# The conditioner's denominator in a PSUM bank, one accumulator for all down products, one bank for the first expert product

## The chip, the cores and the metric

The kernel runs on one core of one Trainium2 chip. The metric is the device time of one execution in microseconds (us); lower is better. A core has five engines with an instruction queue each: TensorE (PE, matrix products, results in PSUM), VectorE (DVE), ScalarE (ACT), GpSimd (POOL, no use of PSUM here) and SyncE (SP, which here issues nearly all DMAs). They run side by side and wait for each other by semaphores. PSUM has eight banks of 128 partitions x 512 fp32 numbers; a matrix product here fills one bank.

## The reference

Two layers over x (4 batches x 512 tokens x 512 channels), each with a conditioner and a feed-forward part:

```
# conditioner, per batch and channel, over time t
ek = exp(min(k, 30));  ekv = ek * v                       # k = v = fside
nf, df = forward scans  a = a * decay + ekv,  b = b * decay + ek
nb, db = the same scans in reverse
num = nf + nb - ekv + exp(u + k) * v
den = df + db - ek + exp(u + k)
y   = sigmoid(x) * (num / max(den, 1e-8)) * (0.8 + 0.2 * tf)
# layer 0: MXFP8 feed-forward, q() rounds blocks of 32 to scaled fp8
h = silu(q(y) @ q(gate_w).T) * (q(y) @ q(up_w).T)         # 512 -> 2048
x = x + q(h) @ q(down_w).T                                # 2048 -> 512
# layer 1: eight experts of rank 128, top 2 of a softmax router on y
x = x + sum_e combine[:, e] * (y @ Wa[e] @ Wb[e])
```

## The kernel before, in words

**Work.** Every fp32-grade product is split into fp16 high and low halves and done as three products, so a 512-wide product over 512 (or four times 128) rows is 12 matmuls of 128x512 (`split_product`). Layer 0 has 64 steps (batch b, quarter q of the 2048 hidden channels, tile i of 128 tokens). A step needs a gate product into `ps_gate`, an up product into `ps_up`, and later a down product into `ps_o[k % 2]`. The down products of one (b, i) that follow each other form a group k (`GROUPS`, 32 of them; in batch 0 each step is its own). A group accumulates in its bank; then VectorE adds the bank to `x_res` (`sum_x1`, L1066). Gate waits for `s_silu` (ScalarE has read the gate bank), up waits for `s_h` (VectorE's `product`, L1036, has read the up bank).

**Order.** One list of 128 units (`UNITS`: 48 weight tiles "w", 16 tiles of y "y", 64 hidden tiles "h") drives all engines: each engine's program loops over the unit number u and emits what stands for u, with fixed lags. A unit is normalised (GpSimd L555), rounded to fp8 by adding and subtracting a constant (ScalarE L715 writes it into `ps_o[2]`, VectorE L1023 and L1029 use it), dequantised (GpSimd L561), split (L708, L566), and turned by TensorE (weights) or by a DMA transpose (y, h). `ps_o[3]` holds the decay factors and the block maxima. In one u TensorE emits gate, then down, then up. VectorE emits rounding of unit u - 2, the h product, maximum, scale, inverse, then the conditioner pieces of this u. `SUMS` puts `sum_x1` into the u after that of the group's last down product.

**Conditioner.** 32 chunks j (eight sets of four chunks c of 128 channels): 0 to 3 before batch 0; 4 to 7 beside batch 0; up to 23 beside batches 0 to 3; 24 to 31 beside the experts. Each goes through stages on VectorE: `cond_a1` (forward scan of the denominator, L936), `cond_a2` (forward scan of the numerator, L946; reverse scan of the denominator into the buffer e, L952), `cond_a3` (denominator L960; reverse scan of the numerator L963; numerator L968), ScalarE's reciprocal by Ln and Exp (`inverse_of`, L672 to L676), then `cond_b` or `base_b` (L998 for layer 0, and `quotient`: L983, L986, L991). e, ekv and the other chunk buffers lie in SBUF (`chunk_buffers`): L960, L983, L986, L991 and L998 each read two SBUF operands. GpSimd makes ekv and eu*f (L573, L579).

**Experts.** 32 expert steps g = (b, e). TensorE: `first` (y @ Wa[e], 12 matmuls, into `ps_gate` or `ps_up` by turns), `spread` (the combine weights, turned into `ps_t`), `second` (m @ Wb[e], into `ps_o[0..3]`). ScalarE copies the spread weights (L770); VectorE scales the first product (`expert`, L1140); ScalarE makes the high half (L778) and GpSimd the low half (L583) for `second`. In step g TensorE emits first(g + 1), which waits for the scaling of g - 1, before second(g - 1); in steps with a conditioner chunk (even g up to 14) the spread comes after both, in others between them. `logits` (L1351) and `norms` (L1358) are the router's.

## Time and profile before

| | |
|---|---|
| time, median of 3 | 1008.34 us (1007.86 to 1008.77) |
| the profiled execution | 1008.49 us, span 1006.8 us |
| TensorE (PE) busy | 834.1 us, 83% of the span |
| VectorE (DVE) busy | 798.9 us, 79% |
| ScalarE (ACT) busy | 567.9 us, 56% |
| GpSimd (POOL) busy | 553.9 us, 55% |
| mean granted clock of TensorE | 0.95 of full speed |

The page of the profile also follows the chain of work that ended last: 51% of it is TensorE, 20% VectorE, 11% ScalarE, 9% issue. Shares over the whole span mix stages with different limits, so the rows below are mostly of one stage each. "Idle before" is the time in which an engine stood still just ahead of an instruction, with the instruction that released it behind the arrow. Line numbers (L1066) are those of the kernel before.

### The profile page before, as it was taken

The numbers are of one execution on the slowest core, as the hardware profiler recorded it, in microseconds if no ns is written. First come the engines' busy times: TensorE is split into PE (matmuls) and PEld (weight loads), VectorE is DVE, ScalarE is ACT, GpSimd is POOL, SyncE is SP. The second block draws the span as 40 slices with busy tenths as digits, with TensorE's granted clock in tenths as the row PEclk, the third lists the DMA queues.
The fourth block names the chain that finished last, engine by engine and source line by source line (L and its number), as shares of the span: only waits on it lengthen the run. The fifth ranks groups of instructions, "written<-read, shape, count | busy, mean of one in ns | idle before, by whom it ended". The sixth has DMA issues, their size and how long they took to land.

```text
span 1006.8 us, 11862 instructions
## 1 busy us (share of the span) xinstructions
PE 834.1 (83%) x3920; PEld 417.6 (41%) x3920; DVE 798.9 (79%) x1251; ACT 567.9 (56%) x869; POOL 553.9 (55%) x467
## 2 busy tenths in 40 slices
PE   2224687877787999999999999999878968978998
PEld 1112343433343444444444444454334634634554
DVE  6997599898989998899888898877946798696221
ACT  6655546557577665666656676556526437535321
POOL 3445676757676666566566676563634624641421
PEclk9999989879899999999999999999989788788999
DMA  6121322314141262222422242222742002001011
GB/s 209 32 94 32 85 62 74 77 49 85 42 136 22 63 177 52 56 63 63 126 63 63 63 95 53 53 43 63 198 112 87 26 17 84 1 0 43 1 42 42
DMA packets 113453, 69.22 MB, mean 69 GB/s; under 512 B 89072, under 2 KB 93168, under 8 KB 112752
## 3 DMA queue, kind: packets, MB, share of 16 engines
q1 hardware_dynamic: 107616, 63.22, 24.7%
q10 hardware_dynamic: 5776, 5.24, 1.7%
q8 instruction: 31, 0.51, 0.2%
q14 instruction: 30, 0.25, 0.1%
HBM read 39.08 MB, written 8.39 MB: 47 GB/s over the span
## 4 chain that ended last, share of the span: by engine, by line
PE 51%; DVE 20%; ACT 11%; issue 9%; POOL 5%; DMA 3%; SPq 0%; DVEq 0%; ACTq 0%; POOLq 0%
PE ps_up L1245 15%; PE ps_gate L1245 14%; PE ps_o L1245 10%; PE ps_o L1389 5%; DVE ps_o L1047 2%; DVE qp L1023 2%; POOL qp L555 2%; PE ps_m L1351 2%; POOL qp L561 2%; DVE fwd_d L936 2%; DMA f_nat<-in_fside_BxSxS_dram 1%; DVE src L1036 1%; PE ps_t L1252 1%; ACT L860 1%; POOL split L566 1%
## 5 line engine op out<-in xcount | busy, mean ns | idle before, releaser
L561 POOL TENSOR_TENSOR qp<-qp,scale 128x512 f32<-128x512 f32 x128 | 134.1, 1047 | 187.9 <-DVE qp L1029 187.6
L555 POOL TENSOR_TENSOR qp<-src,rinv 128x512 f32<-128x512 f32 x128 | 152.5, 1191 | 89.2 <-DVE rinv L1060 87.2
L1245 PE MATMUL ps_gate<-wg,yT 128*128 128x512 f16 x768 | 189.5, 400 | 5.2 <-ACT silu L723 3.2
L1245 PE MATMUL ps_up<-wu,yT 128*128 128x512 f16 x768 | 177.6, 381 | 8.0 <-DVE src L1036 8.0
L1245 PE MATMUL ps_o<-wd,hx 128*128 128x512 f16 x768 | 178.8, 383 | 5.0 <-DMA hx<-split 4.9
L715 ACT ACTIVATE ps_o<-qp 128x512 f32<-128x512 f32 x128 | 76.8, 600 | 112.4 <-DVE qp L1029 111.8
L1245 PEld LDWEIGHTS ps_gate<-wg,yT 128*128 128x128 f16 x768 | 78.4, 103 | 99.1 <-issue 19.0
L1245 PEld LDWEIGHTS ps_up<-wu,yT 128*128 128x128 f16 x768 | 74.9, 98 | 98.1 <-DVE src L1036 11.5
L1245 PEld LDWEIGHTS ps_o<-wd,hx 128*128 128x128 f16 x768 | 75.5, 99 | 95.1 <-DMA hx<-split 6.9
L566 POOL TENSOR_TENSOR split<-qp,split 128x512 f16<-128x512 f32 x80 | 101.7, 1271 | 8.6 <-ACT split L708 8.5
L1047 DVE TENSOR_REDUCE ps_o<-src 128x16 f32<-128x512 f32 x128 | 88.3, 690 | 17.1 <-ACT src L730 12.0
L583 POOL TENSOR_TENSOR wd<-qp,wd 128x512 f16<-128x512 f32 x32 | 42.6, 1330 | 103.2 <-ACT wd L778 103.2
L1023 DVE SCALAR_TENSOR_TENSOR qp<-ps_o,qp 128x512 f32<-128x512 f32 x128 | 85.4, 667 | 10.0 <-ACT ps_o L715 9.8
L1029 DVE SCALAR_TENSOR_TENSOR qp<-ps_o,qp 128x512 f32<-128x512 f32 x128 | 88.5, 692 | 4.4
L1389 PE MATMUL ps_o<-wu,wd 128*128 128x512 f16 x384 | 87.8, 379 | 0.0
L708 ACT ACTIVATE split<-qp 128x512 f16<-128x512 f32 x80 | 50.3, 629 | 40.2 <-POOL qp L561 40.1
L1036 DVE SCALAR_TENSOR_TENSOR src<-ps_up,silu 128x512 f32<-128x512 f32 x64 | 43.7, 683 | 23.2 <-PE ps_up L1245 23.1
L778 ACT ACTIVATE wd<-qp 128x512 f16<-128x512 f32 x32 | 20.0, 626 | 63.0 <-DVE qp L1140 63.0
L860 ACT ACT_TABLE_LOAD x43 | 55.2, 1283 | 0.8
L1389 PEld LDWEIGHTS ps_o<-wu,wd 128*128 128x128 f16 x384 | 37.6, 98 | 40.8
L723 ACT ACTIVATE silu<-ps_gate 128x512 f32<-128x512 f32 x64 | 37.9, 593 | 23.1 <-PE ps_gate L1245 22.8
L770 ACT ACTIVATE silu<-ps_t 128x512 f32<-128x512 f32 x32 | 19.0, 593 | 51.2 <-PE ps_t L1369 51.2
(205 smaller groups left out, 1416.2 us busy)
## 6 DMA issues: line engine op xcount, KB each, us to landing
f_nat<-in_fside_BxSxS_dram SPq DMA_DIRECT2D x6, 1024.0 KB, 6.2
src<-in_L_ffn_gate_w_dram SPq DMA_DIRECT2D x16, 256.0 KB, 2.6
x_nat<-in_x_dram SPq DMA_DIRECT2D x4, 1024.0 KB, 8.2
x_res<-in_x_dram SPq DMA_DIRECT2D x16, 256.0 KB, 2.7
src<-in_L_ffn_up_w_dram SPq DMA_DIRECT2D x16, 256.0 KB, 2.7
src<-in_L_ffn_down_w_dram SPq DMA_DIRECT2D x16, 256.0 KB, 3.1
x_dram<-x_res SPq DMA_DIRECT2D x16, 256.0 KB, 2.8
x_nat<-x_dram SPq DMA_DIRECT2D x3, 1024.0 KB, 5.3
```

Source lines behind the costliest of these rows:

```text
L555: nc.gpsimd.tensor_tensor(blocks(qp[:, u % 4, :]), blocks(src[:, u % 4, :]), spread(rinv[:, u % 4, :]), ALU.mult).then_inc(s_qp, 1)
L561: nc.gpsimd.tensor_tensor(at, at, spread(scale[:, u % 4, :]), ALU.mult).then_inc(s_deq, 1)
L566: nc.gpsimd.tensor_tensor(split[:, n % 3, 1, :], qp[:, u % 4, :], split[:, n % 3, 0, :], ALU.subtract).then_inc(s_lo, 1)
L708: nc.scalar.activation(split[:, n % 3, 0, :], qp[:, u % 4, :], ACT.Copy).then_inc(s_hi, 1)
L715: nc.scalar.activation(constant_of(u), qp[:, u % 4, :], ACT.Abs, scale=1.0 / DOWN20 - 1.0).then_inc(s_rc, 1)
L860: nc.scalar.preload_act_table_set("natural_log_exp_and_others")
L1023: v.scalar_tensor_tensor(out=q, in0=constant_of(u), scalar=LEAST, in1=q, op0=ALU.max, op1=ALU.add).then_inc(s_qt, 1)
L1029: v.scalar_tensor_tensor(out=q, in0=constant_of(u), scalar=LEAST, in1=q, op0=ALU.max, op1=ALU.subtract).then_inc(s_nq, 1)
L1036: v.scalar_tensor_tensor(out=src[:, u % 4, :], in0=ps_up[:, :], scalar=-(2.0 ** (KH - KY - KW)), in1=silu[:, g % 2, :], op0=ALU.mult, op1= ...
L1047: v.tensor_reduce(amax[:, u % 2, :], blocks(src[:, u % 4, :]), AX.X, ALU.max, apply_absolute_value=True).then_inc(s_amax, 1)
L1245: ins = t.matmul(bank_, lhs(a, k), rhs(c, k), start=first and k == 0 and n == 0, stop=last and k == nk - 1 and n == 2)
L1389: ins = t.matmul(ps_o[i][:, :], mT[:, a, e % 4, P * i:P * i + P], wb[:, c, e, :], start=e == 0 and n == 0, stop=e == NE - 1 and n == 2)
```

## The change

The denominator of every chunk goes to a PSUM bank: `ps_gate` and `ps_o[1]` by turns for chunks 0 to 3, `ps_o[1]` for 4 to 23, `ps_up` for 24 to 31. For chunks 0 to 3 the reverse scan of the numerator and the numerator go to `ps_up`. All down products share `ps_o[0]`; in one u TensorE emits gate, up, down; the sum of a group is emitted in the u of its last down product, behind the conditioner pieces, and a group's first down product waits for the previous group's sum. Every first expert product goes to `ps_gate` and waits for the scaling of the step before it (g for g + 1); it is emitted last in its step, behind `second`, the spread and the norms.

```diff
-    SUMS = {u + 1: GROUP_OF[n] for u, n in DOWNS.items() if GROUPS[GROUP_OF[n]][3] == n}
+    SUMS = {u: GROUP_OF[n] for u, n in DOWNS.items() if GROUPS[GROUP_OF[n]][3] == n}
...
+        def denominator_of(j, c):
+
+            if j < KC:
+                return (ps_gate, ps_o[1])[c % 2][:, :]
+            if j < KC * (NB + 2):
+                return ps_o[1][:, :]
+            if j >= KC * (NB + 2):
+                return ps_up[:, :]
+            return chunk_buffers(j, c)[0]
+
+        def numerator_of(j, c):
+
+            if j < KC:
+                return ps_up[:, :], ps_up[:, :]
+            return chunk_buffers(j, c)[3], num[:, :]
...
-                inverse_of(j, chunk_buffers(j, c)[0])
+                inverse_of(j, denominator_of(j, c))
...
-                v.tensor_tensor_scan(e[:, ::-1], dd, fwd_d[:, ::-1], ini[:, 1:2], ALU.mult, ALU.add).then_inc(s_cd, 1)
+                if j >= KC:
+                    dve.wait_ge(s_ce, j * NCE)
+                elif j >= 2:
+                    dve.wait_ge(s_ce, (j - 1) * NCE)
+                v.tensor_tensor_scan(denominator_of(j, c)[:, ::-1], dd, fwd_d[:, ::-1], ini[:, 1:2], ALU.mult, ALU.add).then_inc(s_cd, 1)
...
-                v.scalar_tensor_tensor(out=e, in0=e, scalar=k, in1=eu_,
+                v.scalar_tensor_tensor(out=den, in0=den, scalar=k, in1=eu_,
...
-                e = chunk_buffers(j, c)[0]
+                e = denominator_of(j, c)
...
-                v.scalar_tensor_tensor(out=x_res[:, i, :], in0=ps_o[k % 2][:, :], scalar=2.0 ** -(KH + KW),
+                v.scalar_tensor_tensor(out=x_res[:, i, :], in0=ps_o[0][:, :], scalar=2.0 ** -(KH + KW),
...
-                v.scalar_tensor_tensor(out=ms[:, e % 4, :], in0=ps_e[e % 2][:, :], scalar=2.0 ** -KM,
+                v.scalar_tensor_tensor(out=ms[:, e % 4, :], in0=ps_gate[:, :], scalar=2.0 ** -KM,
...
-                if g == GROUPS[k][2] and k >= 2:
-                    pe.wait_ge(s_x1, k - 1)
+                if g == GROUPS[k][2] and k >= 1:
+                    pe.wait_ge(s_x1, k)
...
-                if e < 2 and isinstance(b, int) and b == 0:
-                    pe.wait_ge(s_silu if e == 0 else s_h, 16 * NB)
+                if b or e:
+                    pe.wait_ge(s_m, b * NE + e)
                 else:
-                    pe.wait_ge(s_m, b * NE + (e - 1))
...
-                if 1 < after < NB * NE:
-                    if after % NE == 0:
-                        pe.wait_ge(s_ylo, (b + 2) * KC)
-                    first(after // NE, after % NE)
-                late = g in LATE["f"]
-                if late and g:
+                if g:
                     second((g - 1) // NE, (g - 1) % NE)
...
                 if following and e == NE - 1:
                     spread(b + 1, 0)
+                if 0 < after < NB * NE:
+                    if after % NE == 0:
+                        pe.wait_ge(s_ylo, (b + 2) * KC)
+                    first(after // NE, after % NE)
...
+                if u in UPS:
+                    product("up", UPS[u])
                 if u in DOWNS:
                     down(DOWNS[u])
-                if u in UPS:
-                    product("up", UPS[u])
```

## Rows read from the trace of the kernel before

**Rows 1.** The page's first line: span and instructions of the profiled execution.
```profile
span 1006.8 us, 11862 instructions
```

**Rows 2.** Busy time by stage: stretch, its length, engines' busy us, TensorE's clock, DMA.
```profile
0.00:83.00 83.00, 21.52 (x73) 13.00 (x74) 71.26 (x106) 49.65 (x76) 34.46 (x37) 1.00 0.32 105
...
100.00:330.00 230.00, 176.82 (x793) 86.08 (x792) 198.17 (x359) 139.67 (x234) 152.81 (x140) 0.90 0.29 70
330.00:700.00 370.00, 365.88 (x1779) 176.10 (x1778) 324.45 (x497) 236.51 (x348) 230.93 (x194) 1.00 0.31 72
...
754.00:908.00 154.00, 125.33 (x592) 70.22 (x592) 122.64 (x157) 78.85 (x116) 71.18 (x44) 0.87 0.11 36
908.00:1006.80 98.80, 92.61 (x468) 48.60 (x468) 31.27 (x57) 32.59 (x50) 26.66 (x22) 0.96 0.09 33
```

**Rows 3.** Timeline, 47 to 83 us: start, duration, engine, line, operation.
```profile
47.83 1.59 POOL L579 TENSOR_TENSOR wg<-wu,wg 128x512 f32<-128x512 f32 x1
48.34 1.63 DVE L986 SCALAR_TENSOR_TENSOR wu<-wu,rd 128x512 f32<-128x512 f32 x1
...
81.06 0.69 DVE L986 SCALAR_TENSOR_TENSOR wu<-wu,rd 128x512 f32<-128x512 f32 x1
```

**Rows 4.** The page's groups: count, busy us, mean ns, idle before.
```profile
L1023 DVE SCALAR_TENSOR_TENSOR qp<-ps_o,qp 128x512 f32<-128x512 f32 x128 | 85.4, 667 | 10.0 <-ACT ps_o L715 9.8
```

**Rows 5.** Groups of VectorE's instructions, 0 to 83 us.
```profile
L983 DVE SCALAR_TENSOR_TENSOR wu<-wu,rd 128x512 f32<-128x512 f32 x4 | 6.6, 1641 | 0.0
...
L986 DVE SCALAR_TENSOR_TENSOR wu<-wu,rd 128x512 f32<-128x512 f32 x4 | 4.7, 1162 | 0.1
L968 DVE SCALAR_TENSOR_TENSOR num<-wg,kb 128x512 f32<-128x512 f32 x4 | 4.0, 991 | 1.0 <-DVE wg L963 0.6
L960 DVE SCALAR_TENSOR_TENSOR wu<-wu,kb 128x512 f32<-128x512 f32 x4 | 3.6, 900 | 0.0
L998 DVE SCALAR_TENSOR_TENSOR num<-th,num 128x512 f32<-128x512 f32 x4 | 3.5, 882 | 0.0
```

**Rows 6.** The same groups, 100 to 300 us.
```profile
L983 DVE SCALAR_TENSOR_TENSOR eku<-eku,rd 128x512 f32<-128x512 f32 x4 | 2.8, 708 | 3.5 <-ACT rd L676 3.5
```

**Rows 7.** Timeline, two down products and the start of VectorE's next step.
```profile
150.73 2.75 PE L1245 MATMUL ps_o<-wd,hx 128*128 128x512 f16 x12
...
152.22 0.63 DVE L1023 SCALAR_TENSOR_TENSOR qp<-ps_o,qp 128x512 f32<-128x512 f32 x1
...
197.41 2.75 PE L1245 MATMUL ps_o<-wd,hx 128*128 128x512 f16 x12
...
198.46 0.63 DVE L1023 SCALAR_TENSOR_TENSOR qp<-ps_o,qp 128x512 f32<-128x512 f32 x1
```

**Rows 8.** Groups of VectorE's instructions, 754 to 908 us.
```profile
L986 DVE SCALAR_TENSOR_TENSOR wu<-wu,rd 128x512 f32<-128x512 f32 x7 | 11.5, 1639 | 0.2
...
L991 DVE SCALAR_TENSOR_TENSOR y_two<-num,ncb,wu 128x512 f32<-128x512 f32 x7 | 10.2, 1452 | 0.8
...
L983 DVE SCALAR_TENSOR_TENSOR wu<-wu,rd 128x512 f32<-128x512 f32 x7 | 6.2, 890 | 4.0 <-ACT rd L676 4.0
```

**Rows 9.** Timeline, 780 to 799 us, around the router's logits.
```profile
780.75 6.97 PE L1351 MATMUL ps_m<-rw,y_two 128*128 128x9 f32 x32 [1.11 <-issue]
...
794.84 0.60 ACT L770 ACTIVATE silu<-ps_t 128x512 f32<-128x512 f32 x1 [6.64 <-PE ps_t L1369]
...
798.03 0.69 DVE L977 TENSOR_SCALAR wu<-wu 128x1024 f32<-128x1024 f32 x1 [6.34 <-ACT wu L668]
```

**Rows 10.** Timeline of TensorE, 905 to 930 us.
```profile
910.77 1.12 PE L1252 MATMUL ps_m<-ident,x_nat 128*128 128x128 f32 x4 [4.45 <-ACT hx L788]
911.68 5.31 PE L1245 MATMUL ps_gate<-wd,wg 128*128 128x512 f16 x12
```

**Rows 11.** Timeline, one expert step of the tail.
```profile
990.72 0.69 DVE L1140 SCALAR_TENSOR_TENSOR qp<-ps_gate,silu 128x512 f32<-128x512 f32 x1 [4.92 <-ACT silu L770]
...
992.15 1.15 POOL L583 TENSOR_TENSOR wd<-qp,wd 128x512 f16<-128x512 f32 x1 [4.46 <-ACT wd L778]
```

More of the change, by code:

```diff
@@ L942, in cond_a2 @@
                 at = j * NCD
-                e, _, _, ekv_ = chunk_buffers(j, c)
+                ekv_ = chunk_buffers(j, c)[3]
                 dd = decay(layer, j, c, b)
@@ L951, in cond_a2 @@
                 dve.wait_ge(s_cd, at + 1)
-                v.tensor_tensor_scan(e[:, ::-1], dd, fwd_d[:, ::-1], ini[:, 1:2], ALU.mult, ALU.add).then_inc(s_cd, 1)
+                if j >= KC:
[3 more added lines that the diff above has]
+                v.tensor_tensor_scan(denominator_of(j, c)[:, ::-1], dd, fwd_d[:, ::-1], ini[:, 1:2], ALU.mult, ALU.add).then_inc(s_cd, 1)
             def cond_a3(layer, j, c, b):
                 at = j * NCD
-                e, f_, eu_, ekv_ = chunk_buffers(j, c)
+                _, f_, eu_, _ = chunk_buffers(j, c)
+                den = denominator_of(j, c)
+                back, num_ = numerator_of(j, c)
                 dd = decay(layer, j, c, b)
@@ L959, in cond_a3 @@
                 dve.wait_ge(s_cd, at + 3)
-                v.scalar_tensor_tensor(out=e, in0=e, scalar=k, in1=eu_,
+                v.scalar_tensor_tensor(out=den, in0=den, scalar=k, in1=eu_,
                                        op0=ALU.mult, op1=ALU.add).then_inc(s_cd, 1)
                 dve.wait_ge(s_ini, j * 2 + 2)
-                v.tensor_tensor_scan(ekv_[:, ::-1], dd, fwd_n[:, ::-1], ini[:, 0:1], ALU.mult, ALU.add).then_inc(s_cd, 1)
-                dve.wait_ge(s_pu, j * NPU + 2)
                 if j:
                     dve.wait_ge(s_ce, j * NCE)
+                v.tensor_tensor_scan(back[:, ::-1], dd, fwd_n[:, ::-1], ini[:, 0:1], ALU.mult, ALU.add).then_inc(s_cd, 1)
+                dve.wait_ge(s_pu, j * NPU + 2)
                 dve.wait_ge(s_cd, at + 5)
-                v.scalar_tensor_tensor(out=num[:, :], in0=ekv_, scalar=k, in1=f_,
+                v.scalar_tensor_tensor(out=num_, in0=back, scalar=k, in1=f_,
                                        op0=ALU.mult, op1=ALU.add).then_inc(s_cd, 1)
@@ L1219, in _ @@
                     cond_a2(j // NB, j * KC + c, c, j % NB)
+                if u in SUMS:
+                    sum_x1(SUMS[u])
                 if u in ROWS:
@@ L1413, in expert_step @@
                     logits(b + 1)
-                if 1 < after < NB * NE:
-                    if after % NE == 0:
-                        pe.wait_ge(s_ylo, (b + 2) * KC)
-                    first(after // NE, after % NE)
-                late = g in LATE["f"]
-                if late and g:
+                if g:
                     second((g - 1) // NE, (g - 1) % NE)
-                if late:
+                if g in LATE["f"]:
                     j, c = LATE["f"][g]
@@ L1425, in expert_step @@
                     spread(b, e + 1)
-                if g and not late:
-                    second((g - 1) // NE, (g - 1) % NE)
                 if following and e == AT_NORMS:
@@ L1463, in _ @@
                     spread(0, 0)
-                if u == LASTS + 17:
-                    first(0, 1)
             pe.wait_ge(s_wlo, 8)
```

12 lines of the change are left out of this document (5 added, 7 removed).

## The prediction

> **What bounds the kernel now.** I read the stage table first [rows 2], because one average hides four limits. From 0 to 83 us (first batch's conditioner) VectorE is busy 71.26 of 83.00 us and TensorE 21.52: VectorE bounds. From 100 to 330 us (weights streamed beside batch 0) VectorE is busy 198.17 of 230, TensorE 176.82 at a granted clock of 0.90: a loop of both. From 330 to 700 us TensorE is busy 365.88 of 370 at clock 1.00: it alone bounds. From 754 to 908 us (first half of the experts, with eight more conditioner chunks) VectorE is busy 122.64 of 154 and TensorE's clock is 0.87. After 908 us TensorE bounds again, 92.61 of 98.80.
>
> Then I read the VectorE groups by line. The same line takes very different times. L986 took 1.63 us while GpSimd's L579 ran and 0.69 us when alone [rows 3]. Both read two SBUF operands. An instruction with one PSUM operand doesn't show it: L1023 averages 667 ns over 128 [rows 4], all over the kernel and beside a busy GpSimd. So the denominator's move to PSUM is worth the difference, wherever VectorE is the bound. This is what I price.
>
> **Part 1, first stage (0 to 83 us).** Of each chunk, L960, L983 and L986 now work on a PSUM operand, and for these four chunks L968 and L998 too. I take 0.69 us for each, the value of L986 alone, 0.02 us above L1023. From [rows 5]: L983 6.6 - 2.8 = 3.8; L986 4.7 - 2.8 = 1.9; L968 4.0 - 2.8 = 1.2; L960 3.6 - 2.8 = 0.8; L998 3.5 - 2.8 = 0.7. Sum 8.4 us. VectorE is the bound, but a reciprocal from ScalarE may now be late at a place or two, so I take 7.8 (bounds 5 and 8.4). The added waits on the previous quotient cost nothing: in VectorE's program the previous chunk's quotient (stage b) stands ahead of the step that waits.
>
> A scan that writes PSUM is nowhere in the trace. L1023 with and L986 without a PSUM operand differ by 0.02 us, so I bound it by 0.1 us either way for each scan, 1.6 us for the 16 chunks on the path, and take 0. The trace has no VectorE instruction that reads and writes one PSUM bank; I bound it by L1023 (0.67 us) and, above, by the 0.90 us mean of L960 [rows 5], say half of the way, 0.79, and take 0.69; the upper bound would cost 64 x 0.1 = 6.4 us over the four instructions of 16 chunks.
>
> The Trainium skill, "VectorE: DVE Perf Modes", section on the TRN2 errata, speaks against the change: it gives a PSUM source 120 cycles of fixed cost and an SBUF source 58, at 0.96 GHz 65 ns more for each instruction. By it four instructions in the 16 chunks on the path would give back an estimated 4.1 us. The trace does not agree: L1023 at 667 ns and L986 alone at 690 ns [rows 3, 4]. I go by the trace.
>
> **Part 2, batch 0 (100 to 330 us).** Here the contended lines are already quick: L983 takes 708 ns [rows 6]. I count no gain. But there is a cost. The sum into x_res (L1066) moves from the next step to the end of the step whose down product it reads, and VectorE stops for that product. The product that starts at 150.73 us runs 2.75 us, to 153.5, while VectorE had finished that step at 152.2 and gone on to L1023 [rows 7]: 1.2 us of stall, behind which stand the rounding of the next unit, GpSimd's dequantisation and TensorE's transposes. I compared all eleven down products of 100 to 300 us this way: five end after VectorE's step (1.2, 1.5, 1.7, 1.4, 0.6; the second pair of [rows 7] is the 1.7, 200.2 against 198.5), six before it. Sum 6.4 us. ScalarE's in-order queue carries such a delay on, and idle VectorE time nearby takes some of it. I take +5 (bounds 0 and 10).
>
> **Part 3, the dense middle (330 to 754 us).** VectorE is relieved here too, but TensorE has only 370 - 365.88 = 4.1 us of idle time in 330 to 700 [rows 2]: the gain is hidden beneath it. The order gate, up, down instead of gate, down, up is the same cycle turned: an up product still has two products between it and its predecessor, so the wait for L1036 (which reads the up bank) has the same slack. Down products get 2.59 us more for their transposed input. The wait of a group's first down product for the previous sum is covered: it stands behind an up product that waits for an L1036 issued after that sum. Where down follows up in the same step VectorE may stop for it (by at most one product, 2.75 us, at a place; TensorE has its next two products to do meanwhile). I take -3 for 300 to 700, of which 1.5 is the last contended chunk before TensorE becomes the bound, and 0 for 700 to 754: the last chunk's relief stands against the last down groups, which now need the sum before them.
>
> **Part 4, experts with conditioner (754 to 908 us).** From [rows 8], seven chunks at 0.69 us: L986 11.5 - 4.8 = 6.7; L991 10.2 - 4.8 = 5.4; L983 6.2 - 4.8 = 1.4; together 13.5. L960 would add 1.2, but its steps are paced by ScalarE's queue: I count none. L991 reads the denominator as its second operand; its other one stays in SBUF, so it too loses the pair.
> The new order in a step gives more. Around the router's logits VectorE waited 6.34 us at L977 for an exponential, which stood behind the copy at 794.84 us, behind a spread that followed the logits (780.75 + 6.97 = 787.7), an expert's first product and a second one [rows 9]. From 787.7 to 794.8 are 7.1 us for first, second (2.75 each at full clock), spread and a part at the lower clock. The first product now comes after the spread: about 2.4 us less, twice (g = 4 and 12): 4.7. Sum 18.2; I take 17, since with one bank the first product waits for the scaling L1140 of this step and not the one before.
> What that costs: between two L1140 VectorE has 6 to 12 us of other work here, longer than one product, so the bank is no limit. What is lost is TensorE's lead of one product when the PE-bound tail begins (2.75 us), and the 4.45 us that it stood idle there before [rows 10] gives it back.
>
> **Part 5, the tail (908 us on).** A step is first 2.59, second 2.59, spread 0.43. L1140 takes 0.69 us behind the first product, and TensorE meanwhile has a second product and a spread, 3.0 us: no stall. The low half that the second product needs (L1140 starts at 990.72, GpSimd's L583 ends at 993.30 [rows 11]: 2.6 us) has a whole step. I take 0.
>
> **Sum.** -7.8 + 5 - 3 + 0 - 17 + 0 = -22.8. The profiled execution took 1008.49 us (span 1006.8 [rows 1] and 1.7 around it), the median of three is 1008.34, so it stands for them: 1008.49 - 22.8 = 985.7; I say 986.
>
> **Rivals.**
> A, slower: the tail's clock. At 911.68 us, behind idle time, a first product took 5.31 us [rows 10] instead of 2.75: the lower of the clock's two levels. In the last 15 steps TensorE now waits in each step for L1140, where before it never did. If this leaves it idle and the clock falls, each of 30 products costs 5.31 - 2.75 = 2.56 us more. For half of them: 15 x 2.56 = 38, that is 1024. It decides from 9 products on (22.8 / 2.56, with the rest as forecast). For: single bank, no lead. Against: the 3.0 us of cover. Chance 0.10.
> B, the relief is hidden in the experts also: ScalarE's queue or the logits pace the steps, half of 17 comes, and the stalls of part 2 cost 10. -7.8 + 10 - 3 - 8.5 = -9.3: 999. For: ScalarE waits at several places there. Chance 0.17.
> C, the change doesn't do what it says: a PSUM operand beside an SBUF one still stalls behind GpSimd in these lines. Then +5 - 4.7 and little else: 1008.5, within 0.2%. Against: L1023. Chance 0.05.
> D, larger: no stall in batch 0, all L960s pay, a shorter first stage keeps the clock up: -8.4 - 6 - 24 = -38: 970. Chance 0.10.
> The forecast, as 976 to 995: chance 0.58.
>
> About 0.2% (2 us) is what a measurement can tell from no change. Faster 0.84, same 0.04, slower 0.12. Range 972 to 1003.
>
> **What would show it.** Means of L960, L983, L986 and L991 near 0.69 us in every stage; the first gate product about 8 us earlier; VectorE waiting for ps_o at the sum some 5 to 10 times, over 1 us each, between the first gate product and the dense middle; that middle as long as before; the stretch of 754 to 908 us, from the first L1140 to the 17th, some 17 us shorter; tail steps of 5.6 us. I am wrong in part 1 or 4 if the means come down and the stages don't, in part 2 if the waits are there and that stretch is not longer, and A holds if first products of the tail take 5 us.

## The result, and the profile after

The kernel after takes 999.26 us (median; 997.84 to 1002.53), the kernel before 1008.56 us beside it. By the medians that is 9.3 us faster; the ratio is 0.9899, its interval 0.9853 to 0.9945. The forecast was 22.8 us faster. The profiled executions differ by about the same amount (998.81 against 1008.49 us; spans 997.1 against 1006.8 [rows 1]), so the two traces can be laid side by side. (Of the experiments below, down_first and first_only had one disturbed execution each, the profiled one, of 2956.9 and 2173.4 us: their times are medians of the other three, and no row of theirs is shown.)

The page of the kernel after: VectorE has lost 47.6 us of work (751.3 us against 798.9), which is what the change was for. Below it are three groups of the same page, which answer to what I had not priced.

```profile
span 997.1 us, 11894 instructions
...
PE 836.2 (84%) x3920; PEld 412.2 (41%) x3920; DVE 751.3 (75%) x1251; ACT 564.1 (57%) x869; POOL 530.5 (53%) x467
...
L1267 PE MATMUL ps_up<-wu,yT 128*128 128x512 f16 x768 | 183.1, 390 | 18.5 <-DVE src L1059 17.8
...
L1046 DVE SCALAR_TENSOR_TENSOR qp<-ps_o,qp 128x512 f32<-128x512 f32 x128 | 85.6, 669 | 11.3 <-ACT ps_o L731 11.3
...
L1089 DVE SCALAR_TENSOR_TENSOR x_res<-ps_o,x_res 128x512 f32<-128x512 f32 x32 | 21.9, 685 | 46.2 <-PE ps_o L1267 45.9
```

VectorE stood still for 46.2 us ahead of the sum into x_res (L1089, the old L1066), and TensorE for 18.5 us ahead of up products. In the kernel before the second number is 8.0 us, and before the sum it is 10.4 us.

Where the time went is seen best with the same events in several traces. "h n" is the start of the n-th h product (L1036, after L1059), "g n" that of the n-th scaling in the expert part (L1140, after L1162). The first column is the kernel before, in us from the start of its span; the others say how much later (+) or earlier (-) the event is, each from the start of its own span. The kernels beside "after" are experiments, told below.

```
event  before   after  ends_only  sums_next  order_only  sum_early  both_two_banks
h0      110.4    -9.5      -9.1       -8.9        +0.5       -0.1            +0.2
h15     329.6    -3.3      -9.5      -10.1        +0.2       +7.4            +8.0
h32     465.5    +0.8      -9.6      -11.5        -0.1       +7.1           +12.3
h48     600.6    -0.2     -10.2      -12.7        +4.1       +7.6           +14.7
h60     702.4   +11.8     -10.2       -6.2        +7.5       +9.5           +25.3
g0      753.7   +10.4     -11.6       -6.5        +7.5       +9.7           +25.0
g4      786.4    +8.9     -13.0       -8.0        +7.5       +9.7           +25.0
g6      811.6    +1.9     -18.4      -15.4        +7.6       +9.9           +26.2
g16     907.5    -8.9     -31.3      -27.9        +7.6       +9.9           +26.3
end    1006.8    -9.7     -30.4      -27.0        +7.6      +10.0           +26.7
```

The column "after" alone says most. The first stage gave 9.5 us, from g0 to g16 the experts gave 19.3 (+10.4 to -8.9). Between h0 and g0 19.8 us were lost, where I had counted +5 and -3. Two executions of the same instructions differ too: the run order_late below is the kernel before up to unit step 103, and yet it is 2.2 us ahead of it at h15, h32 and h40. So a difference of some 2 us between two columns says little from h15 on.

The same instructions in the first stage of the kernel after (groups of VectorE, 0 to 74 us; the answers to [rows 5]):

```profile
L990 DVE SCALAR_TENSOR_TENSOR ps_up<-ps_up,kb,wg 128x512 f32<-128x512 f32 x4 | 3.0, 758 | 0.5
L1021 DVE SCALAR_TENSOR_TENSOR num<-th,ps_up 128x512 f32<-128x512 f32 x4 | 2.6, 651 | 0.0
L972 DVE TENSOR_TENSOR_SCAN ps_o<-ps_o,ini,fwd_d 128x512 f32<-128x512 f32 x2 | 2.6, 1278 | 0.1
...
L982 DVE SCALAR_TENSOR_TENSOR ps_o<-ps_o,kb,wu 128x512 f32<-128x512 f32 x2 | 1.4, 714 | 0.0
...
L1008 DVE SCALAR_TENSOR_TENSOR ps_o<-ps_o,rd 128x512 f32<-128x512 f32 x2 | 1.4, 698 | 0.1
```

and beside the experts (764 to 899 us; answers to [rows 8]):

```profile
L1013 DVE SCALAR_TENSOR_TENSOR y_two<-num,ncb,ps_up 128x512 f32<-128x512 f32 x7 | 5.2, 748 | 0.8
L1008 DVE SCALAR_TENSOR_TENSOR ps_up<-ps_up,rd 128x512 f32<-128x512 f32 x7 | 4.9, 700 | 0.2
L1005 DVE SCALAR_TENSOR_TENSOR ps_up<-ps_up,rd 128x512 f32<-128x512 f32 x7 | 4.9, 697 | 3.4 <-ACT rd L692 3.4
```

L1008 (the old L986) fell from 1162 and 1639 ns to about 700, L1013 (L991) from 1452 to 748. The prices of single instructions were right to within 0.07 us (the dearest is L990, the old L968, with 758 ns for the 690 that I had taken). What failed is the middle of the kernel.

### The profile page after: what moved, and what is told of

Read it like the earlier page. It is cut to its first block, busy times and chain, and to the rows that moved or that the text cites. A ratio compares the mean times of both kernels' runs of the same rounds, so it can differ in the third digit from the quotient of the medians.

```text
span 997.1 us, 11894 instructions
## 1 busy us (share of the span) xinstructions
PE 836.2 (84%) x3920; PEld 412.2 (41%) x3920; DVE 751.3 (75%) x1251; ACT 564.1 (57%) x869; POOL 530.5 (53%) x467
## 4 chain that ended last, share of the span: by engine, by line
PE 48%; DVE 18%; issue 11%; ACT 8%; POOL 8%; DMA 1%; POOLq 0%; ACTq 0%; DVEq 0%
PE ps_gate L1267 15%; PE ps_up L1267 11%; PE ps_o L1267 11%; PE ps_o L1410 5%; POOL qp L577 3%; POOL qp L571 2%; DVE qp L1046 2%; DVE src L1059 2%; DVE ps_o L1070 2%; POOL split L582 1%; DVE fwd_n L962 1%; PE ps_m L1274 1%; PE ps_m L1372 1%; DVE fwd_d L952 1%; PE ps_t L1390 1%
## 5 line engine op out<-in xcount | busy, mean ns | idle before, releaser
L1267 PE MATMUL ps_up<-wu,yT 128*128 128x512 f16 x768 | 183.1, 390 | 18.5 <-DVE src L1059 17.8
L1267 PE MATMUL ps_gate<-wg,yT 128*128 128x512 f16 x768 | 193.6, 406 | 4.4 <-ACT silu L739 2.4
L571 POOL TENSOR_TENSOR qp<-src,rinv 128x512 f32<-128x512 f32 x128 | 144.7, 1131 | 95.7 <-DVE rinv L1083 94.0
L582 POOL TENSOR_TENSOR split<-qp,split 128x512 f16<-128x512 f32 x80 | 92.8, 1160 | 17.2 <-ACT split L724 17.1
L1046 DVE SCALAR_TENSOR_TENSOR qp<-ps_o,qp 128x512 f32<-128x512 f32 x128 | 85.6, 669 | 11.3 <-ACT ps_o L731 11.3
L1410 PE MATMUL ps_o<-wu,wd 128*128 128x512 f16 x384 | 92.9, 394 | 0.1
L1052 DVE SCALAR_TENSOR_TENSOR qp<-ps_o,qp 128x512 f32<-128x512 f32 x128 | 88.5, 691 | 4.4
L1162 DVE SCALAR_TENSOR_TENSOR qp<-ps_gate,silu 128x512 f32<-128x512 f32 x32 | 21.9, 685 | 51.1 <-PE ps_gate L1267 50.9
L1059 DVE SCALAR_TENSOR_TENSOR src<-ps_up,silu 128x512 f32<-128x512 f32 x64 | 43.7, 682 | 19.7 <-PE ps_up L1267 18.8
L1089 DVE SCALAR_TENSOR_TENSOR x_res<-ps_o,x_res 128x512 f32<-128x512 f32 x32 | 21.9, 685 | 46.2 <-PE ps_o L1267 45.9
```

What stands on the lines that cost most here:

```text
L571: nc.gpsimd.tensor_tensor(blocks(qp[:, u % 4, :]), blocks(src[:, u % 4, :]), spread(rinv[:, u % 4, :]), ALU.mult).then_inc(s_qp, 1)
L582: nc.gpsimd.tensor_tensor(split[:, n % 3, 1, :], qp[:, u % 4, :], split[:, n % 3, 0, :], ALU.subtract).then_inc(s_lo, 1)
L1046: v.scalar_tensor_tensor(out=q, in0=constant_of(u), scalar=LEAST, in1=q, op0=ALU.max, op1=ALU.add).then_inc(s_qt, 1)
L1052: v.scalar_tensor_tensor(out=q, in0=constant_of(u), scalar=LEAST, in1=q, op0=ALU.max, op1=ALU.subtract).then_inc(s_nq, 1)
L1059: v.scalar_tensor_tensor(out=src[:, u % 4, :], in0=ps_up[:, :], scalar=-(2.0 ** (KH - KY - KW)), in1=silu[:, g % 2, :], op0=ALU.mult, op1= ...
L1267: ins = t.matmul(bank_, lhs(a, k), rhs(c, k), start=first and k == 0 and n == 0, stop=last and k == nk - 1 and n == 2)
```

## The experiments

All times are medians; ratios are to runs of the kernel before on the same chip. A ratio and a difference of two medians can disagree by 2 to 3 us.

| kernel | us | ratio [95% interval] |
|---|---|---|
| after | 999.3 | 0.9899 [0.9853, 0.9945] |
| ends_only | 979.1 | 0.9687 [0.9651, 0.9724] |
| sums_next | 980.5 | 0.9693 [0.9650, 0.9736] |
| order_only | 1015.8 | 1.0063 [1.0042, 1.0084] |
| sum_early | 1018.6 | 1.0086 [1.0057, 1.0115] |
| both_two_banks | 1035.0 | 1.0262 [1.0231, 1.0293] |
| wait_only | 1029.6 | 1.0221 [1.0203, 1.0239] |
| down_first | 984.6 | 0.9766 [0.9735, 0.9797] |
| order_late | 1011.5 | 1.0028 [1.0013, 1.0044] |
| order_early | 1012.3 | 1.0036 [1.0020, 1.0052] |
| late_sbuf | 986.9 | 0.9790 [0.9764, 0.9816] |
| late_two_banks | 988.3 | 0.9784 [0.9756, 0.9812] |
| first_only | 1000.9 | 0.9922 [0.9904, 0.9941] |
| late_old_order | 1038.8 | 1.0289 [1.0254, 1.0324] |
| sum_ahead | 983.5 | 0.9762 [0.9735, 0.9789] |
| hyb_a | 977.5 | 0.9704 [0.9683, 0.9725] |
| hyb_b | 978.4 | 0.9701 [0.9681, 0.9721] |

### Is the loss in the middle, and is it the early sum?

**ends_only**: the kernel after, but chunks 4 to 23 in SBUF, two accumulators, gate, down, up, and the sum one step later.

```diff
-            if j < KC * (NB + 2):
-                return ps_o[1][:, :]
...
-    SUMS = {u: GROUP_OF[n] ...
+    SUMS = {u + 1: GROUP_OF[n] ...
...
-                split_product(ps_o[0][:, :], ...
+                split_product(ps_o[k % 2][:, :], ...
```

> Changed against the kernel after: the denominators of chunks 4 to 23 are back in SBUF, the down products use two accumulators by turns, TensorE's order is gate, down, up and the sum into x_res stands in the step after, as in the kernel before. Only the first stage (chunks 0 to 3) and the expert part keep the change. Theory S (VectorE stops in the step for its own down product, in the middle of the kernel): both ends keep their gains, -9.8 us at the first h product and -19.3 us from the first to the 17th scaling of the expert part, and the middle costs nothing: 1008.3 - 29 = 979 us, between 976 and 984. Rival M (the middle gives back whatever the first stage gains, whatever its own form, since something else paces it): 1008.3 - 19.3 = 989 us.

Measured 979.1 us. The column of the table keeps -9.1 to -10.2 from h0 to h60: nothing is lost in the middle, and rival M falls. (The expectation's -9.8 us at the first h product is -9.5 when both traces are counted from the start of their span.)

**sums_next**: the kernel after, only the sum at its old place in VectorE's program.

```diff
-    SUMS = {u: GROUP_OF[n] ...
+    SUMS = {u + 1: GROUP_OF[n] ...
...
+                if u in SUMS:
+                    sum_x1(SUMS[u])
                 if u in COND["b"]:
```

> Changed against the kernel after: only the place of the sum into x_res in VectorE's program. It is emitted in the step after that of its group's last down product, ahead of the conditioner pieces, as in the kernel before; one accumulator and the order gate, up, down stay. Theory S (VectorE stops for the down product of its own step): the roughly 5 us of batch 0 and 15 us of the dense middle come back, 999.3 - 20 = 979 us, up to 985 if TensorE's wait for the single accumulator costs a little. Rival A1 (the single accumulator is what costs): the wait is moved to TensorE, so it stays at 999 us or gets slower, up to 1005.

Measured 980.5 us. The place of one instruction in VectorE's program was worth 18.8 us, with the single accumulator and the new TensorE order still there. So the accumulator that all down products share is not what costs here.

**sum_early**: the kernel before, only with `SUMS` at u and the sum behind the conditioner pieces.

> The kernel before with one edit: the sum into x_res is emitted in the step of its group's last down product, behind the conditioner pieces. Two accumulators and the order gate, down, up stay. Theory S as I hold it needs both, the early sum and the down product last in its step; here the down product ends 2.6 us earlier in a step, so the stall is small: 0 to 5 us slower, 1008 to 1013 us. A stronger form of S (the early sum alone does it): 15 to 20 us slower, 1023 to 1028 us. Rivals A1 and O (the single accumulator, or the order): no change, 1008 us.

Measured 1018.6 us, +8.7 by the ratio: more than I expected of the weak form, half of the strong one. In the table it loses 7.4 us by h15, nothing from there to h48, and about 2 after it.

**order_only**: the kernel before, only with `product("up", ...)` ahead of `down(...)` in TensorE's loop.

> The kernel before with one edit: in a step TensorE emits gate, up, down instead of gate, down, up. Theory S: the order alone costs nothing while the sum is a step later: 1008.3 us, within 2 us. Rival O (the order itself costs the middle, since a late h product stops the up product and the down product behind it can no longer fill the gap): 8 to 15 us slower, 1016 to 1023 us.

Measured 1015.8 us, +6.4 by the ratio. My expectation was wrong: the order costs on its own. The loss comes after h40.

**both_two_banks**: the two edits together.

> The kernel before with two edits together: gate, up, down in a step of TensorE, and the sum into x_res in the step of its group's last down product behind the conditioner pieces. Two accumulators stay, nothing of the conditioner or the experts changes. If the two costs measured alone only add up: 1008.5 + 7 + 10 = 1025 to 1026 us. Theory S with interaction (with the down product last, VectorE has to wait one product, 2.6 us, longer at each sum, also in the dense middle): more than the sum, from the kernel after's own milestones 1008.5 + 5.5 in batch 0 + 14.6 + 3 = 1031 us, between 1029 and 1035. Rival A1 (part of the kernel after's loss is the single accumulator): less, 1020 us.

Measured 1035.0 us, +26.4, against 6.4 + 8.7 = 15.1 if they only added. The remaining 11.3 us (9.0 by the last row of the table) are an interaction of the two.

**down_first**: the kernel after, only with down ahead of up.

> The kernel after with one edit: in a step TensorE emits gate, down, up as in the kernel before. The early sum and the single accumulator stay. Theory S (the loss comes from a down product that ends late in the step whose sum reads it): the early sum costs only what it did alone, 10 us, and the relief of the middle 3 us is kept: 979 + 10 - 3 = 986 us, between 983 and 989. Rival A1 (the single accumulator costs): a group's first down product now stands ahead of up and waits for the sum of the group before, so little comes back: 996 us or more.

Measured 984.6 us, so the order costs 14.6 us where the sum is early (999.26 - 984.62; 13.4 by the ratios).

The four corners, on the kernel before: 1008.5 (neither), 1015.8 (order), 1018.6 (sum), 1035.0 (both). On the kernel after: 980.5 (order), 984.6 (sum), 999.3 (both); the corner with neither edit was not run there. In the first family the pair costs far more than its parts. In the second each edit costs 15 to 19 us on top of the other, about twice what it costs alone in the first.

### How it costs

Much of it stands in one row of TensorE's waits from 90 to 770 us, that of the up product (columns: total us, times, longest). The kernel before:

```profile
PE ps_up L1245 <- DVE src L1036: 8.0, 6, 2.7
```

order_only:

```profile
PE ps_up L1245 <- DVE src L1036: 15.4, 12, 2.7
```

both_two_banks:

```profile
PE ps_up L1245 <- DVE src L1036: 22.0, 14, 3.8
```

order_only waits 7.4 us more there than before, and ends 7.6 us later. both_two_banks waits 14.0 us more there and ends 26.7 later: the row holds about half of its loss. The rest is mostly of batch 0, where it has lost 7.8 us by h15 (TensorE's waits for tiles that GpSimd's L561 dequantises grow from 27.0 to 33.2 us), and of the clock, told below. An up product waits for the h product of the step before, which frees the up bank. With down ahead of up, TensorE does the down product in that time; with up first, the down product stands behind the waiting up product and the time is lost.

The early sum feeds the same wait. A piece of the kernel after (timeline, in the dense middle):

```profile
663.70 2.75 PE L1267 MATMUL ps_o<-wd,hx 128*128 128x512 f16 x12
...
666.49 0.69 DVE L1089 SCALAR_TENSOR_TENSOR x_res<-ps_o,x_res 128x512 f32<-128x512 f32 x1 [3.72 <-PE ps_o L1267]
667.10 0.68 DVE L1046 SCALAR_TENSOR_TENSOR qp<-ps_o,qp 128x512 f32<-128x512 f32 x1
...
668.42 0.68 DVE L1059 SCALAR_TENSOR_TENSOR src<-ps_up,silu 128x512 f32<-128x512 f32 x1
668.59 1.05 POOL L577 TENSOR_TENSOR qp<-qp,scale 128x512 f32<-128x512 f32 x1 [4.83 <-DVE qp L1052]
...
669.16 2.76 PE L1267 MATMUL ps_up<-wu,yT 128*128 128x512 f16 x12
```

VectorE stops 3.72 us for the down product, which is the last of its step. Behind the sum stand the next rounding (L1046, L1052), for which GpSimd waits 4.83 us, and the h product (L1059), on which the next up product starts at once: TensorE's two products of cover are used up exactly. A little more, and it waits too. The waits of VectorE for such a product, in 600 to 764 us of the kernel after:

```profile
DVE x_res L1089 <- PE ps_o L1267: 32.7, 8, 9.8
```

That is 32.7 of the page's 45.9 us, in eight stops. Four of them are longer than one product: 3.24, 3.72, 8.47 and 4.11 us, at 623.7, 666.5, 687.5 and 708.5 us. (The last stop, of 9.8 us, is at the end of the middle, where the kernel before stops twice for 10.4 us in all.)

A wait of TensorE can also cost more than its own length. Four rows of the kernel after (timeline of TensorE):

```profile
701.42 4.45 PE L1267 MATMUL ps_up<-wu,yT 128*128 128x512 f16 x12 [2.37 <-DVE src L1059]
705.71 2.75 PE L1267 MATMUL ps_o<-wd,hx 128*128 128x512 f16 x12
...
714.88 4.45 PE L1267 MATMUL ps_up<-wu,yT 128*128 128x512 f16 x12 [3.83 <-DVE src L1059]
...
735.04 4.45 PE L1267 MATMUL ps_up<-wu,yT 128*128 128x512 f16 x12 [2.42 <-DVE src L1059]
```

Each of these up products takes 4.45 us instead of 2.75, partly at the lower of the clock's two levels. The mean granted clock from 600 us to the end of the middle is 0.98 in the kernel before and 0.95 in the kernel after (stages, columns as in [rows 2], in that order):

```profile
600.00:754.00 154.00, 143.40 (x689) 68.42 (x687) 121.19 (x185) 82.88 (x121) 84.83 (x69) 0.98 0.38 88
600.00:764.00 164.00, 147.88 (x681) 68.95 (x680) 114.64 (x184) 83.73 (x122) 80.83 (x69) 0.95 0.32 79
```

From h15 to g0 the products that fall partly into the lower level take 9.9 us more than at full clock in the kernel after (6.7 of it in four up products behind waits of 2.4 to 3.8 us) and 2.9 us in the kernel before: 7.0 of the 13.6 us lost there. TensorE's idle time grows by 8.5 us in the same stretch (22.4 against 13.9). Together that is 15.5, so 1.9 us are made good somewhere that no row here places. Not every long wait brings the lower level: in the kernel before one of 2.70 us ahead of an up product at 723.55 us doesn't.

**wait_only** separates the stop from the work that is moved: the kernel before with up first and

```diff
+                if u + 1 in SUMS:
+                    dve.wait_ge(s_down, GROUPS[SUMS[u + 1]][3] + 1)
                 if u in ROWS:
```

> The kernel before with the order gate, up, down and one added wait: at the end of the step of a group's last down product VectorE waits for that product; the sum itself stays in the next step, with two accumulators. Theory S (it is the stop itself, not the 0.7 us of the sum nor what it writes): as slow as the run both_two_banks, 1033 to 1036 us. Rival (moving the sum's work and what hangs on it is part of the cost): between, 1020 to 1028 us.

Measured 1029.6 us. Of the 19.2 us from order_only (1015.8) to both_two_banks (1035.0) the bare stop is 13.8, 72%. The other 5.4 us come with moving the sum itself, whose 0.69 us then stand behind the stop; no run says how. I had expected all of it to be the stop.

**order_late** and **order_early**: up ahead of down from unit step 103 on, or up to 102, on the kernel before.

```diff
+                up_first = u >= 103      # order_early: u < 103
+                if up_first and u in UPS:
+                    product("up", UPS[u])
                 if u in DOWNS:
                     down(DOWNS[u])
-                if u in UPS:
+                if not up_first and u in UPS:
```

> The kernel before with gate, up, down only from unit step 103 on, gate, down, up ahead of it. Theory (the order costs where the up product has to wait for the h product of the step before, and the down product behind it can't fill that time; this is so only in the last hidden tiles, where VectorE's steps are as long as TensorE's): nearly the whole cost of order_only, 1008.4 + 6 to 7.5 = 1015 us. Rival (the phase of the two engines has to be shifted over many steps before that): at most half, 1011 us.

> The kernel before with gate, up, down only up to unit step 102. Theory: 1008.4 us, within 2. Rival: 1012 us.

Measured +2.8 and +3.6 us by the ratios: both halves cost, and the rival's numbers were right. The traces agree with the wait and not with a shift in phase over many steps: order_early loses 3.2 us from h40 to h44, with one wait of 1.96 us ahead of the up product at 525.62 us, which then takes 4.45 us, and order_late 4.2 us from h44 to h60, with six waits of 0.6 to 2.0 us between 624 and 710 us (the kernel before has two there, of 0.75 and 0.18). The places are few, and lie in the second half of the middle.

### The expert part

**late_sbuf**: ends_only, but the denominators of the eight late chunks in SBUF again.

> The kernel of the run ends_only, but the denominators of the eight late chunks (beside the experts) are in SBUF as before; one bank for the first expert product and the new order of an expert step stay. This splits the 20 us that the expert part gained. By the prediction's working 13.5 us are the relief of the quotient's instructions and 4.7 the order: 979.1 + 13.5 = 993 us, between 990 and 995. Rival (the order does it, and the relief is mostly hidden): 985 us or less.

**late_two_banks**: late_sbuf with `(ps_gate, ps_up)[e % 2]` for the first product, waiting for the scaling two steps back.

> The kernel of the run late_sbuf with two banks by turns for the first expert product, so that it waits for the scaling two steps back; the new order of an expert step stays. If the single bank costs nothing there: 986.9 us, within 1.5. Rival (the single bank costs a TensorE wait in steps with a conditioner chunk or at the start of the tail): 984 us or less.

**first_only**: the kernel before with nothing but `denominator_of` and `numerator_of` for chunks 0 to 3.

> The kernel before with nothing but the first stage's denominators and numerators (chunks 0 to 3) in PSUM banks. From the first h product's shift of 9.3 us, kept through the middle: 1008.4 - 9.5 = 999 us. Against late_two_banks it shows what the new order of an expert step is worth alone: 4.7 us by the prediction, 11.5 by the run late_sbuf (999 - 986.9 = 12).

Measured 986.9, 988.3 and 1000.9 us. The single bank costs nothing that shows (986.9 against 988.3). The relief of the late chunks is worth 986.9 - 979.1 = 7.8 us (10.4 by the ratios) and not 13.5. The order of an expert step is worth 1000.9 - 988.3 = 12.6 us by the medians (13.9 by the ratios), or 9.6 by the traces (late_two_banks goes from -9.6 at g0 to -19.2 at the end), and not 4.7. The prediction had the sum right and its terms wrong.

Why the relief is smaller: in the trace of ends_only g16 comes 11.5 us before that of late_sbuf (0.9 of it existed at g0), yet its end only 8.2 us before. TensorE takes over as the bound there (busy 96.02 of the 100 us from 876 us on), and 3.3 us are given back. The rest, from 10.6 to 13.5, no run places.

Why the order is worth more: the 2.4 us at each of two places were right (in the kernel before ScalarE's copy at 794.84 us follows the end of the logits by 7.1 us [rows 9]; in the kernel after it is 798.52 against 790.12 + 3.64, that is 4.8 us; at the second place 7.3 and 4.8). But the logits themselves became shorter. Timeline of the kernel after:

```profile
790.12 3.64 PE L1372 MATMUL ps_m<-rw,y_two 128*128 128x9 f32 x32
...
798.52 0.60 ACT L786 ACTIVATE silu<-ps_t 128x512 f32<-128x512 f32 x1 [1.41 <-PE ps_t L1390]
...
801.71 0.69 DVE L999 TENSOR_SCALAR wu<-wu 128x1024 f32<-128x1024 f32 x1 [2.40 <-ACT wu L684]
```

3.64 us where the kernel before took 6.97 [rows 9]. Over both places (groups of TensorE), the kernel before:

```profile
L1351 PE MATMUL ps_m<-rw,y_two 128*128 128x9 f32 x64 | 13.9, 362 | 2.2 <-issue 2.2
```

late_two_banks:

```profile
L1366 PE MATMUL ps_m<-rw,y_two 128*128 128x9 f32 x64 | 8.0, 265 | 0.9 <-issue 0.9
```

5.9 us less for the same 64 products. With 2 x 2.4 = 4.8 that is 10.7, about the 9.6 seen. What made them short is the clock. Stages inside the two blocks of logits (columns as in [rows 2]), of the kernel before:

```profile
781.00:787.00 6.00, 6.00 (x30) 6.00 (x30) 5.93 (x7) 3.67 (x5) 4.25 (x2) 0.50 0.01 3
860.00:866.00 6.00, 6.00 (x29) 5.79 (x29) 5.97 (x6) 3.58 (x7) 4.88 (x3) 0.50 0.00 1
```

and of the kernel after:

```profile
790.00:793.00 3.00, 3.00 (x30) 3.00 (x28) 2.93 (x4) 3.00 (x5) 1.44 (x1) 1.00 0.02 5
859.00:862.00 3.00, 3.00 (x29) 3.00 (x30) 3.00 (x2) 1.34 (x3) 2.92 (x2) 1.00 0.01 3
```

Both blocks of the kernel before ran at the lower level, both of the kernel after at full clock; and the kernel before's own first block of logits, in the middle at 669.55 us, took 3.64 us at a granted clock of 1.00. In the kernel before TensorE had stood idle just ahead of the first of the two slow blocks: 1.11 us directly before it [rows 9], and 2.08 us before the one product ahead of that (timeline of the kernel before):

```profile
778.99 0.66 PE L1252 MATMUL ps_t<-ident,wg 128*128 128x128 f32 x4 [2.08 <-ACT silu L770]
```

The mean granted clock of the expert stretch is 0.87 there [rows 2] and 0.91 in the kernel after (stages, columns as in [rows 2]):

```profile
764.00:899.00 135.00, 117.86 (x595) 63.70 (x593) 110.01 (x158) 78.81 (x116) 65.57 (x44) 0.91 0.12 42
```

**late_old_order**: ends_only with one bank, but first ahead of spread and second as before.

> The kernel of the run ends_only, but TensorE's order in an expert step is the old one: the first expert product ahead of the second and, in steps with a conditioner chunk, of the spread; one bank stays, so the first product waits for the scaling of the step before, with nothing emitted between them to cover it. Denominators of late chunks stay in PSUM. If the order were worth only the prediction's 4.7 us: 984 us. Theory: with one bank the cover is gone in every one of 31 steps, the wait being about 0.7 us of scaling plus its signals for each, so 979.1 + 4.7 + 31 x 1 = 1015 us, between 1000 and 1020.

Measured 1038.8 us, 59.7 more than ends_only and more than I expected. Groups of TensorE over the whole expert part:

```profile
L1265 PE MATMUL ps_gate<-yT,wg 128*128 128x512 f16 x192 | 58.0, 466 | 26.7 <-DVE qp L1160 26.7
L1265 PE MATMUL ps_gate<-wd,wg 128*128 128x512 f16 x180 | 57.6, 487 | 30.3 <-DVE qp L1160 30.3
```

and of ends_only:

```profile
L1265 PE MATMUL ps_gate<-yT,wg 128*128 128x512 f16 x192 | 47.4, 399 | 0.0
L1265 PE MATMUL ps_gate<-wd,wg 128*128 128x512 f16 x180 | 42.3, 385 | 0.9 <-DVE qp L1160 0.8
```

TensorE waits 57.0 us for scalings, and the matmuls of the first products take 466 and 487 ns each instead of 399 and 385. The stage from g0 to g16 has a granted clock of 0.80 in late_old_order:

```profile
744.00:919.00 175.00, 131.94 (x578) 66.76 (x576) 107.34 (x156) 78.77 (x116) 63.04 (x44) 0.80 0.09 32
```

and of 0.92 in ends_only:

```profile
742.00:876.00 134.00, 115.99 (x596) 64.19 (x594) 109.81 (x157) 78.61 (x116) 65.57 (x44) 0.92 0.12 42
```
 
This is rival A's mechanism (a wait for the scaling in each step, and a lower clock). It is real, but most of it falls outside the tail where A had put it: 41.3 of the 61.5 us between the two traces come from g0 to g16, and 18.5 behind g16, where the granted clock is 0.94 against 0.96. The new order keeps the wait away, because second and spread stand between the scaling and the next first product.

### Versions that could beat both

**sum_ahead**: the kernel after with `SUMS` at u + 1, the sum between rounding and h product, and gate, down, up.

> The kernel after with the sum into x_res in the step after its group's last down product, between the rounding and the h product, and TensorE's order gate, down, up. One accumulator, all denominators in PSUM. VectorE then has no stop for a product of its own step, and TensorE has the down product to fill in ahead of up. Theory: 979.1 us of ends_only less the 6 us that the relief of the middle is worth (979.1 + 7.3 - 980.5): 973 us. Rival A1 (a group's first down product now waits on TensorE for a sum that VectorE reaches only after its rounding): 2 us for each of some 15 groups, 1000 us.

Measured 983.5 us: between theory and rival. In 600 to 745 us of its trace TensorE now waits for the sum (groups):

```profile
L1267 PE MATMUL ps_o<-wd,hx 128*128 128x512 f16 x191 | 48.3, 408 | 12.4 <-DVE x_res L1089 12.4
...
L1267 PE MATMUL ps_up<-wu,yT 128*128 128x512 f16 x171 | 39.4, 379 | 0.8 <-DVE src L1059 0.8
```

Here one accumulator does cost: the down product waits ahead of up. The Trainium skill, "Perfetto Trace Analysis", section on matmuls, says that independent matmul groups should rotate through different PSUM banks, so that emptying one overlaps the next. This trace agrees with its 12.4 us. sums_next doesn't (980.5 us with one accumulator): there TensorE waits 6.0 us for a sum, all at the last two down groups from 733 us on, where the kernel before waits 5.0 us for the transposed h tiles (hx), and nowhere else in the middle. Its down products stand behind the up product.

**hyb_a** and **hyb_b**: two mixtures. hyb_a is sums_next up to unit step 109, then two accumulators and down first, with chunks 20 to 23 in SBUF; hyb_b has down first and the early sum in steps 75 to 108 as well.

```diff
+    SPLIT = 23
+    def acc(k):
+        return 0 if k < SPLIT else (k + 1) % 2
...
+                ahead = u >= 110      # hyb_b: 75
+                if ahead and u in DOWNS:
+                    down(DOWNS[u])
                 if u in UPS:
                     product("up", UPS[u])
-                if u in DOWNS:
+                if not ahead and u in DOWNS:
                     down(DOWNS[u])
```

> The kernel sums_next (sum one step later, gate, up, down, one accumulator) up to unit step 109; from step 110 on gate, down, up with two accumulators by turns, and the denominators of chunks 20 to 23 in SBUF so that the second accumulator's bank is free. The order's cost fell almost wholly into those steps (h40 to h60 in the run order_only, 7 us), the relief's gain before them. Theory: sums_next keeps its -12 us of h48, then nothing is lost: 975 us, 973 to 978. Rival (the order's cost is not in the late steps but comes with the first late product anywhere): 980 us.

> As hyb_a, but in steps 75 to 108 gate, down, up with the sum in the step of its down product (sum_early lost nothing in that stretch), one accumulator there. Theory: the 3 us that the order costs between h36 and h48 come back too: 973 us, 971 to 976. Rival (with one accumulator a group's first down product waits ahead of up for the sum): 980 us or more.

Measured 977.5 and 978.4 us: hyb_a inside its range, hyb_b not. In their traces the cost of the order is gone (h60 at -12.5 and -10.6, where sums_next has -6.2), but they can't be told from ends_only: its interval of the ratio, 0.9651 to 0.9724, holds theirs. ends_only is the simplest of the fast ones: some 30 us below the kernel before, some 20 below the kernel after.

## Why the prediction was right and wrong

**Part 1**, -7.8 predicted, -9.5 in the trace at h0: right in mechanism and a little small. The eight other traces with the same first stage have -8.4 to -9.6 there, so the gain is at or above my bound of 8.4. The bound counted VectorE's side alone, and GpSimd gets quicker too; that this makes the difference is likely and not shown. GpSimd's groups in the first stage of the kernel before:

```profile
L573 POOL TENSOR_TENSOR wg<-wu,wg 128x512 f32<-128x512 f32 x4 | 6.3, 1582 | 0.6 <-DVE wu L977 0.6
L579 POOL TENSOR_TENSOR wg<-wu,wg 128x512 f32<-128x512 f32 x4 | 5.7, 1426 | 0.3
```

and of the kernel after:

```profile
L595 POOL TENSOR_TENSOR wg<-wu,wg 128x512 f32<-128x512 f32 x4 | 5.1, 1266 | 0.3
L589 POOL TENSOR_TENSOR wg<-wu,wg 128x512 f32<-128x512 f32 x4 | 5.1, 1266 | 0.6 <-DVE wu L999 0.6
```

By the medians first_only gives 7.6 us (7.9 by its ratio), so the true size is between 7.5 and 10.

The bound for a scan that writes PSUM and the one for an instruction that reads and writes one bank both came out near the value taken: 1278 ns for L972, 700 ns for L1008. The same scan into SBUF, in the first stage of the kernel before:

```profile
L952 DVE TENSOR_TENSOR_SCAN wu<-ps_o,ini,fwd_d 128x512 f32<-128x512 f32 x4 | 5.0, 1262 | 1.6 <-ACT ini L688 1.6
```
 The dearer PSUM source of the Trainium skill ("VectorE: DVE Perf Modes", section on the TRN2 errata) didn't show: L1008 with its PSUM operand averages 698 and 700 ns, L986 alone took 690 [rows 3].

**Part 2**, +5 predicted: -9.5 at h0, -3.3 at h15, that is +6.2. Right, by the mechanism named: from 90 to 326 us VectorE waits at the sum (L1089) six times, 7.5 us in all, for the 6.4 counted, and sum_early, with that edit alone, loses 7.4 us in the same stretch.

**Part 3** is the step that failed: -3 and 0 predicted, +13.6 from h15 to g0. Two sentences of it are wrong. "The order gate, up, down instead of gate, down, up is the same cycle turned [...] so the wait [...] has the same slack" counts the products between two up products, and that count is the same only where every step has all three. It misses what stands behind the product that waits. TensorE takes its program in order: in the rows above the down product at 705.71 us starts only when the up product that waited is through, and can't fill the time. order_only prices this at 6.4 us. And "VectorE may stop for it (by at most one product, 2.75 us, at a place; TensorE has its next two products to do meanwhile)" costed the stops at nothing in this stretch. The waits reach 8.5 us, three times the bound of one product, they come where VectorE's steps are as long as TensorE's, and they delay the very h product that the up product needs. The sum counts nothing for TensorE's own waits that follow, nor for the products at the lower level of the clock, which are 7.0 of the 13.6 us. The stall was priced against TensorE's cover once, but the cover had gone to the new order: together 26.4 us instead of 15.1. I had treated VectorE as relieved in the middle because TensorE was 99% busy, and looked for a loss on TensorE alone.

The other term of part 3, the relief in the middle, was taken at 3 us. It is about 6 by the medians (979.1 + 7.3 for the order - 980.5 of sums_next = 5.9), about 4 by the traces.

**Part 4**, -17 predicted, -19.3 from g0 to g16: right in sum, by luck, as two errors cancel. The relief is 7.8 to 10.6 instead of 13.5, the order 10 to 14 instead of 4.7. 5.9 us of the second are the logits, whose duration I had left as it was: both blocks ran at the lower of the clock's two levels, and in the kernel after at full clock (in ends_only the first one falls partly into the lower level and takes 4.65 us, so this saving varies).

**Part 5**, 0 predicted: +0.9 from g16 to g30. Right; rival A's slow first products didn't come in the tail.

**The rivals.** B's 999 us is what came out, but not by B: the experts gave their full gain and batch 0 cost 6, not 10. A fell for this kernel and is shown real by late_old_order. That the wanted pieces could be had without the loss (ends_only) was in none of my cases.

What stays open: how the 5.4 us between wait_only and both_two_banks arise, whether the idle time ahead of the logits is what lowered their clock (in late_two_banks 0.88 us of idle time directly before the first block left it at 1.00, and no run took one without the other), why some long waits bring the lower level and others don't, and the 12.6 against 9.6 us of the expert order, which two medians of three and four executions don't settle.

## What to carry to other kernels

When an engine takes its work in order, price a swap of two instructions by what stands behind the one that waits, and not by how many lie between equals. Two edits that spend the same slack must be priced together: here 6.4 and 8.7 us alone made 26.4. Price a wait of TensorE with the clock that it may lose: here products at the lower level were half of the loss in the middle. An added stop on an engine that is not the bound costs nothing only while the work queued behind it isn't what the bound engine needs next; where both engines' steps are equally long, look there first.

## What the runs showed of the hardware

In this kernel VectorE and GpSimd slow each other while both work on SBUF operands, and one operand of VectorE's in PSUM frees both: L986 1639 to 700 ns beside the experts, GpSimd's L573 1582 to 1266 ns in the first stage. The Trainium skill, "SBUF — State Buffer", section on the two separate sides, says that the pair of ports is locked for a whole instruction and that either side may be the one that waits; the GpSimd rows bear out the second half, which I had left out of the sum.

TensorE's fp32 products of the logits, 32 to a block, took 254 ns each (3.64 us a block) at a granted clock of 1.00 and 362 ns (6.97 us) at 0.50. The largest surprise of the expert part was this, and not an operand's price. A product of 12 matmuls of 128x512 that fell partly into the lower level took 4.4 us instead of 2.75; in the kernel after that happened to all four up products of the middle with a wait of more than 2.3 us ahead, in both_two_banks to three of five.
